# Folding the query and key weights of a self-attention as three split products instead of one float32 product

### What is the reference?

```python
x = x + _L0_xattn_ref(_layernorm(x), ctx_512, Wq, Wkv_expand, Wout)   # softmax over the context, then @ Wout.T
x = x + _L0_attn_ref(_layernorm(x), qkv, o_proj, gamma, beta)

def _L0_attn_ref(x, qkv, o_proj, gamma, beta):
    x_norm = (x - mu) / jnp.sqrt(var + EPS) * gamma + beta
    q = x_norm @ qkv[:, :KEY]
    k = x_norm @ qkv[:, KEY:2 * KEY]
    v = x_norm @ qkv[:, 2 * KEY:]
    scores = jnp.einsum('bsk,btk->bst', q, k) * scale
    ...
    return attn @ v @ o_proj + residual
```

### What does the change do?

The fold of Wqk is made with `three`, like the others: 48 fp32r matmuls instead of 16 float32 ones. For this the query and key weights, 128 x 4096, are split: the high part goes to QKH, the low part to QKL, which lies over the raw weights. VectorE splits the pieces of k = 0 (two copies and two subtractions of 128 x 512) between its softmax steps of groups 0 and 1. GpSimd splits the other three quarters (six copies and six subtractions of 128 x 512); its pieces wait for signals of VectorE's softmax (`lna_made`, `qk_split_first`, `p0_ready`). Its low part of Wout comes after these, and is cut in three: the first 512 columns follow at once, the next 1024 wait for `s0_ready` 3 (the shift of group 2), the last 512 for `p0_ready` 3 (the division of group 2). On TensorE the fold waits piece by piece for the split.

```diff
--- before.py
+++ after.py
@@ -183,6 +183,8 @@
         WQO = place("WQO", F32R, 8192, M + 16384)
         WQKVO = place("WQKVO", F32R, 8192, M + 24576)
 
+        QKH = place("QKH", F32R, 4096, M + 28672)
+        QKL = place("QKL", F32R, 4096, 11776)
         VOL = place("VOL", F32R, 4096, M + 7168)
         XF = place("XF", F32, 2048, M)
         TT = place("TT", F32, 2048, M + 2048)
@@ -296,6 +298,8 @@
         rates_made, lag_tiles, lag_tiles_rest = sem("rates_made"), sem("lag_tiles"), sem("lag_tiles_rest")
         rt_exp, masks_ready, chosen = sem("rt_exp"), sem("masks_ready"), sem("chosen")
         weights_summed, weights_ready = sem("weights_summed"), sem("weights_ready")
+        lna_made, qk_high_first, qk_split_first = sem("lna_made"), sem("qk_high_first"), sem("qk_split_first")
+        qk_high, qk_split = sem("qk_high"), sem("qk_split")
         vo_high, vo_low, xf_made = sem("vo_high"), sem("vo_low"), sem("xf_made")
         um_made, um_high, um_split = sem("um_made"), sem("um_high"), sem("um_split")
         silu_made, hs_high, hs_split, z_made, x_final = sem("silu_made"), sem("hs_high"), sem("hs_split"), sem("z_made"), sem("x_final")
@@ -573,19 +577,21 @@
                                              .rearrange("p b x -> p (b x)"), start=True, stop=True)
                     filled(("O", g, i), last)
 
-            def fold0(name, n, raw, loaded, k0=0, k1=KC):
+            def fold_qk(n, k0=0, k1=KC):
 
                 if k0 == 0:
-                    pe.wait_ge(loaded, 16)
-                    begin((name, n))
-                o = psum((name, n))
+                    begin(("Wqk", n))
+                o = psum(("Wqk", n))
                 for k in range(k0, k1):
-                    last = pe.matmul(o[:, :], raw[:, 512 * k + P * n:512 * k + P * (n + 1)],
-                                     raw[:, 2048 + 512 * k:2048 + 512 * (k + 1)], start=(k == 0), stop=(k == KC - 1))
+                    if n == 0 and k == 0:
+                        pe.wait_ge(qk_split_first, 2)
+                    elif n == 0:
+                        pe.wait_ge(qk_split, 2 * k)
+                    last = three(o[:, :], [w[:, 512 * k + P * n:512 * k + P * (n + 1)] for w in (QKH, QKL)],
+                                 [w[:, 2048 + 512 * k:2048 + 512 * (k + 1)] for w in (QKH, QKL)], k == 0, k == KC - 1)
                 if k1 == KC:
-                    filled((name, n), last)
-
-            fold_qk = lambda n, *part: fold0("Wqk", n, STG[:, 4096:8192], fold0_in[0], *part)
+                    filled(("Wqk", n), last)
+
             def fold_vo(n):
 
                 if n == 0:
@@ -1606,7 +1612,13 @@
             query_low(1)
 
             scales(0, 0, T, 1e-5)
-            link(dve.tensor_scalar(lna, rs[:, 0, :], HD0 ** -0.5, None, ALU.mult))
+            dve.tensor_scalar(lna, rs[:, 0, :], HD0 ** -0.5, None, ALU.mult).then_inc(lna_made, 1)
+            dve.wait_ge(lna_made, 1)
+
+            def first_low(i):
+                c = slice(2048 * i, 2048 * i + 512)
+                dve.wait_ge(qk_high_first, i + 1)
+                dve.tensor_tensor(QKL[:, c], STG[:, 4096:][:, c], QKH[:, c].bitcast(F32), ALU.subtract).then_inc(qk_split_first, 1)
 
             def mixer_rates():
                 dve.wait_ge(pool_step, 2)
@@ -1646,8 +1658,13 @@
                 low(w_[:, 1, n, :], (name, n), fold0_high, n + 1 + (KC if name == "Wvo" else 0), w_[:, 0, n, :])
 
             softmax0_shift(0)
+            dve.wait_ge(fold0_in[0], 16)
+            for at in (0, 2048):
+                dve.tensor_copy(QKH[:, at:at + 512], STG[:, 4096 + at:4608 + at]).then_inc(qk_high_first, 1)
+            first_low(0)
             softmax0_divide(0)
             softmax0_shift(1)
+            first_low(1)
             softmax0_divide(1)
             softmax0_shift(2)
             fold_low("Wqk", 0)
@@ -2094,8 +2111,40 @@
                 c = slice(512 * m, 512 * (m + 1))
                 pool.wait_ge(wq_high, m + 1)
                 low_rest(WQO[:, 2048:4096][:, c], STG[:, c], WQO[:, c]).then_inc(wq_split_rest, 1)
+            def qk_highs(k):
+                for at in (512 * k, 2048 + 512 * k):
+                    pool.tensor_copy(QKH[:, at:at + 512], STG[:, 4096 + at:4608 + at]).then_inc(qk_high, 1)
+
+            def qk_low(k, i):
+                at = 512 * k + 2048 * i
+                pool.wait_ge(qk_high, 2 * k + i - 1)
+                pool.tensor_tensor(QKL[:, at:at + 512], STG[:, 4096 + at:4608 + at], QKH[:, at:at + 512].bitcast(F32),
+                                   ALU.subtract).then_inc(qk_split, 1)
+
+            def wout_low(lo, hi):
+                return low_rest(WQO[:, 6144 + lo:6144 + hi], STG[:, 2048 + lo:2048 + hi], WQO[:, 4096 + lo:4096 + hi])
+
+            pool.wait_ge(fold0_in[0], 16)
+            pool.wait_ge(lna_made, 1)
+            qk_highs(1)
+            qk_low(1, 0)
+            pool.wait_ge(qk_split_first, 1)
+            qk_low(1, 1)
+            qk_highs(2)
+            pool.wait_ge(p0_ready, 1)
+            qk_low(2, 0)
+            qk_low(2, 1)
+            pool.wait_ge(qk_split_first, 2)
+            qk_highs(3)
+            qk_low(3, 0)
+            pool.wait_ge(p0_ready, 2)
+            qk_low(3, 1)
             pool.wait_ge(wout_high, 1)
-            low_rest(WQO[:, 6144:8192], STG[:, 2048:4096], WQO[:, 4096:6144]).then_inc(wout_split, 1)
+            wout_low(0, 512)
+            pool.wait_ge(s0_ready, 3)
+            wout_low(512, 1536)
+            pool.wait_ge(p0_ready, 3)
+            wout_low(1536, 2048).then_inc(wout_split, 1)
 
             pool.wait_ge(exp_made, 1)
             p_, q, w = sw[:, 0, :, :], sw[:, 2, :, :], lags_raw
```

### What did one profiled run look like?

One profiled execution on the slowest core, in us unless ns is written; L12 is line 12 of the kernel. 1 busy time (PEld: TensorE's weight loads), 2 busy tenths in 40 slices (PEclk: granted clock), 3 DMA queues, 4 the chain that ended last, 5 costly groups with the idle time before them and its releaser, 6 DMA issues.

```text
span 550.5 us, 7737 instructions
## 1 busy us (share of the span) xinstructions
PE 532.3 (97%) x2890; PEld 428.7 (78%) x2890; DVE 360.2 (65%) x710; ACT 281.3 (51%) x518; POOL 166.6 (30%) x200
## 2 busy tenths in 40 slices
PE   6999999999999999999999989989999999999997
PEld 3666787867788876788787778779987888878875
DVE  5888469878879985665574578779767353575400
ACT  5786623497855247554454463544245554763200
POOL 5213630503755033222121136200022433596000
PEclk9999999999999999999999999999999999999999
DMA  8504324260070304204020020301004341210011
GB/s 329 231 2 154 124 105 154 76 229 2 0 296 1 130 35 158 100 1 163 1 97 1 0 96 1 144 2 54 1 1 188 143 147 68 61 46 0 1 38 38
DMA packets 8100, 47.08 MB, mean 86 GB/s; under 512 B 896, under 2 KB 1280, under 8 KB 5120
## 3 DMA queue, kind: packets, MB, share of 16 engines
q1 hardware_dynamic: 8064, 46.59, 22.8%
HBM read 45.54 MB, written 1.05 MB: 85 GB/s over the span
## 4 chain that ended last, share of the span: by engine, by line
PE 71%; DVE 18%; ACT 7%; issue 2%; POOL 1%; DMA 1%; DVEq 0%; ACTq 0%
PE bank L486 13%; PE bank L488 12%; PE bank L487 12%; PE bank L583 2%; PE bank L498 2%; PE bank L824 2%; PE bank L865 2%; PE bank L1082 2%; PE bank L1080 2%; PE bank L1081 2%; PE bank L1049 2%; PE bank L1051 2%; PE bank L1050 2%; DVE CONST L1550 1%; PE bank L571 1%
## 5 line engine op out<-in xcount | busy, mean ns | idle before, releaser
L2166 POOL TENSOR_SCALAR PW<-PW,CONST 128x256 f32<-128x256 f32 x64 | 29.8, 479 | 115.2 <-DVE CONST L1923 106.9
L2087 POOL TENSOR_TENSOR RING<-STG,RING 128x512 fp32r<-128x512 f32 (+1 forms) x27 | 32.0, 1214 | 74.6 <-DVE NX L1576 40.3
L2022 DVE TENSOR_TENSOR STG<-STG,bank 128x512 f32<-128x512 f32 x33 | 22.5, 685 | 42.1 <-ACT STG L1482 42.1
L1414 ACT ACTIVATE PW<-bank,CONST 128x256 f32<-128x256 f32 x32 | 15.2, 474 | 46.8 <-DVE CONST L1905 46.7
L486 PE MATMUL bank<-XT,RING 128*128 128x512 f32 (+1 forms) x104 | 37.5, 360 | 0.2 <-issue 0.2
L487 PE MATMUL bank<-XT,RING 128*128 128x512 f32 (+1 forms) x104 | 37.1, 357 | 0.0
L488 PE MATMUL bank<-XT,RING 128*128 128x512 f32 (+1 forms) x104 | 37.1, 357 | 0.0
L1482 ACT ACTIVATE STG<-bank 128x512 f32<-128x512 f32 x33 | 19.7, 597 | 28.0 <-PE bank L488 14.7
L721 PE MATMUL bank<-FCT,XT 128*128 128x512 f32 x128 | 31.2, 396 | 0.4 <-DVE X L1723 0.2
L749 PE MATMUL bank<-PJT,HT 128*128 128x512 f32 x128 | 30.4, 394 | 0.9 <-ACT HB L1304 0.7
L486 PE MATMUL bank<-WO,CC 128*128 128x512 f32 x64 | 26.6, 416 | 2.3 <-DVE CC L1523 1.3
(11 more groups left out here) (330 smaller groups left out, 1616.8 us busy)
## 6 DMA issues: line engine op xcount, KB each, us to landing
STG<-in_queries SPq DMA_DIRECT2D x4, 2176.0 KB, 9.0
STG<-in_mlp SPq DMA_DIRECT2D x11, 704.0 KB, 4.2
STG<-in_values SPq DMA_DIRECT2D x4, 1280.0 KB, 6.3
STG<-in_fc SPq DMA_DIRECT2D x4, 1024.0 KB, 5.9
STG<-in_pj SPq DMA_DIRECT2D x4, 1024.0 KB, 4.9
STG<-in_fold_qk SPq DMA_DIRECT2D x1, 2048.0 KB, 9.8
STG<-in_fold_vo SPq DMA_DIRECT2D x1, 2048.0 KB, 7.4
WDF<-in_wd SPq DMA_DIRECT2D x2, 1024.0 KB, 7.4
```

What stands on the lines that cost most here:

```text
L2022: dve.tensor_tensor(hh[k % 2], sg[k % 2], bank[bank_of[x] + 1][:, :], ALU.mult).then_inc(*freed(x))
L2087: last = pool.tensor_tensor(dst[:, s], raw[:, s], high[:, s].bitcast(F32), ALU.subtract)
L2166: last = pool.tensor_scalar(pw[:, b % 4, i, :], pw[:, b % 4, i, :], mxs[:, u + 4 + i:u + 5 + i], 1.0, ALU.mult, ALU.mult)
```

### How long did it take before?

| | before |
|---|---|
| time, median of 3 (lowest to highest) | 552.73 us (552.39 to 553.16) |
| the profiled execution: time, span | 552.34 us, 550.5 us |
| TensorE busy | 532.3 us (97% of the span) |
| VectorE, ScalarE, GpSimd busy | 360.2, 281.3, 166.6 us |
| from 37.2 to 63.1 us: TensorE, VectorE, ScalarE, GpSimd busy, of 25.9 us | 25.90, 18.59, 20.45, 10.17 us |
| granted TensorE clock in that stretch | 1.00 of full speed |
| chain that ended last, by engine | PE 71%, DVE 18%, ACT 7% |

### What did the forecast say?

TensorE was taken to bound the stretch up to y0 (63.11 us); its 2.7 us saved become waiting for a late load, and with possible stretching of VectorE's division the sum is +0.3, giving 553.0 us, range 551.2 to 554.4.

### Faster or slower?

The kernel needs nearly the same time, 0.23% more.

| | before | changed |
|---|---|---|
| time, median of 20 | 552.25 us | 553.50 us |
| lowest to highest | 551.73 to 554.21 | 552.69 to 555.07 |
| span of the profiled execution | 550.5 us | 551.4 us |
| TensorE, GpSimd busy | 532.3, 166.6 us | 530.1, 176.0 us |
| y0 starts (chain of waits) | 63.11 us | 64.11 us |

The ratio is 1.0023 with a 95% interval of 1.0016 to 1.0030, which is 0.9 to 1.7 us slower. TensorE has 2.2 us less to do, and the kernel takes longer.

The account below looks back on a forecast made before the run.

Parts of the forecast that it names:

- forecast of no change: Whole kernel: 553.0 us, about +0.3 us taken together, range 551.2 to 554.4; chance of the same time 0.48.
- TensorE's saving: Fold on TensorE before y0: 16 float32 products at 0.86 us become three fp32r matmuls of 0.23 each, saving about 2.7 us.
- another path takes its place: Ahead of y0: GpSimd's held last piece ends at about 47.7 us, fold_vo's load lands at 55.2, ScalarE waits for it.
- From the landing to the start of y0: After 55.2 us: 6.95 us of ScalarE work, 0.6 for a copy, 0.7 for VectorE's low part; y0 at about 63.4.
- The rival, stretched softmax steps: VectorE's softmax: GpSimd's pieces stretch two steps by 0.8 us each, with the late load 554.6 us; chance of slower 0.25.
- load in time: Load of fold_vo ahead of y0: were it in time, TensorE's saving would come through, giving about 550.3 us.

### Why was the prediction right, and the one step that was too short?

**The main cause of the outcome.** The changed kernel is 0.23% slower (0.16 to 0.30), 1.25 us, mainly because the last pieces of Wout's low part on GpSimd wait for the softmax of group 2. They end 2.8 us later (47.9 us instead of 45.06), and the 2 MB load that may only then overwrite their source lands at 55.45 us. ScalarE, whose program has that wait ahead of its work on the last group, stands idle for 1.76 us, and the product with Wout ("y0") on which all the rest depends starts 0.9 us later, counted from the second block of query products. The remaining 0.36 us lie outside the profiled span: the measured time is 2.16 us longer than the span instead of 1.80, in all three kernels with the split and in neither of the two without it. What they are stays open. With these holds put into the kernel before, and nothing else of the change, it took 553.76 us against 552.13; with the changed kernel's load cut in two, so that ScalarE's first copy had its half in time, it took 551.71.

**The number: partly luck.** The forecast of no change was 553.0 us, 0.3 on top of 552.73, the median of three executions. The 20 executions beside the result gave 552.25 for the same kernel, and the change measured 1.25 us, not 0.3. Of the 0.95 us between the two, 0.6 is at y0 and 0.36 outside the span, where the forecast had nothing; the higher base hid half of it.

**TensorE's saving, forecast at 2.7 us: real, but a little less.** The forecast took 0.86 us for a float32 product and three times 0.23 for the split one. A run of four products went from 3.43 us (37.23 to 40.66) to 2.84 (44.93 to 47.77), not to the forecast 2.76, because the first matmul of a run takes 0.31 us and only the next ones 0.23. The fold is made in six such runs, of four, four, two, three, two and one product, so the 16 products took about 11.5 us instead of 13.76. That saves 2.2 us, and TensorE's busy time fell by as much. The starts of the runs and of what follows them, from TensorE's timelines, before and with the change:

```profile
37.23 3.60 PE L583 MATMUL bank<-STG 128*128 128x512 f32 x8
40.66 1.04 PE L559 MATMUL bank<-CONST,PR 128*128 128x128 f32 x8
...
44.93 0.48 PE L490 MATMUL bank<-QKH 128*128 128x512 f32 x1
...
47.77 1.04 PE L563 MATMUL bank<-CONST,PR 128*128 128x128 f32 x8
```

The Trainium skill, in "FP8 and Floating Point Precision" under "TensorE Precision Notes", says that a true float32 product takes four passes through the array; the trace agrees roughly, with 0.86 us for such a product against 0.23 for a single pass.

**That another path takes its place: right.** It was forecast that the last piece of Wout's low part would wait for the division of group 2, that its signal would come at 47.7 us, that the load would take 7.4 and land at 55.2, and that ScalarE would wait for it by 1.0 us. Measured were 47.9, 7.45, 55.45, and an idle time of 1.76 us: ScalarE was done with its earlier work at 53.72 instead of 54.18.

**From the landing to the start of y0: the step that was too short.** The forecast followed ScalarE's packed work (6.95 us; measured 6.71, from 55.48 to 62.19), then the first copy of the transposed output (0.6) and VectorE's low part (0.7), and had y0 at 63.4. By that route y0 could indeed have started at 63.42 (62.80, when VectorE begins, plus 0.62 for one of its four tiles). What was left out is TensorE's own work on the way: the transposes of the attention's output can't begin before ScalarE has made the first two of its four copies of it for the last group (61.45), they take 1.97 us, and the last of the fold's 16 products, 0.70 us, stands behind them in the program and ahead of y0. So y0 started at 64.11. Before the change the same two pieces of work lay in the same place; the forecast counted them as TensorE's own time and not as time behind the load. These 0.69 us are the gap between the forecast y0 and the measured one; the landing, 0.25 us later than forecast, was made good by ScalarE's work, 0.24 us shorter.

**The rival, stretched softmax steps: there, but small.** The forecast's way to end slower, at 554.6 us, was that GpSimd's pieces stretch two softmax steps by 0.8 us each. In the changed kernel one division took 1.37 us instead of 1.23, and the copy of Wout on ScalarE that follows came 0.15 us later, counted from the second block of query products (16.92 instead of 16.77). With Wout's low part made in one go after the split, VectorE's shift of group 2 went from 1.22 to 2.06 us, and the kernel took 552.15 us, against 551.71 with the holds kept and the load cut in two. The holds did what they could do for VectorE: between these two kernels, neither of which waits for the load, TensorE's wait for the softmax of the last group went from 1.03 to 0.64 us and y0 came 0.39 us earlier, though the intervals of their times overlap. The late load that the holds brought cost more.

**Where the rest of TensorE's saving stays even with the load in time.** The forecast had 550.3 us for a load in time, with the whole saving of 2.7. With the load cut in two the kernel took 551.71, and y0 came 0.84 us earlier than before the change, not 2.2. TensorE then waits 0.64 us for VectorE's softmax of the last group and 0.75 us for ScalarE's copies of the attention's output, which stand behind its second copy of loaded weights. It also begins the fold 0.10 us later. 2.2 less 1.39 and less 0.10 is 0.7, near the measured 0.84. In the kernel's time, the 0.36 us outside the span take back nearly half of the 0.84. The float32 fold had been filling in a stretch where ScalarE was busy for 20.45 and VectorE for 18.59 of 25.9 us. No run shows whether another order on ScalarE would bring the rest.

### What carries over to other kernels?

Before work is moved to an engine or held back for another one's sake, follow its last signal to the end: here that signal also gave a staging place back to a load, and the load had only 1.7 us to spare. Count behind a late arrival everything that can only run after it, on each engine, and not just the engine that waits. Where the late part is only half of a load's destination, cutting the load can take the wait away and leave the schedule alone, as it did here. And compare the spans as well as the times: of the 1.25 us lost here, 0.36 lay outside the profile, where no row can explain them.

### What did the runs show of the hardware?

VectorE's `tensor_tensor` on 128x1024 with both inputs in SBUF took 1.22 us alone and 2.06 beside GpSimd's subtractions of 128x512, in the kernel that makes Wout's low part in one go. Of its four subtractions (5.99 us together) only the one that started during VectorE's step was longer, 2.27 us; the others took their 1.28 to 1.29. Beside GpSimd's one-input casts VectorE's step took 1.37, but they overlapped only its first 0.30 us, so the price of a full overlap with casts is not shown. A `tensor_reduce` on the same tile kept its 1.22 us beside GpSimd. The Trainium skill, in "SBUF — State Buffer" under "Who interferes with whom", says that a VectorE instruction with two SBUF inputs contends with a GpSimd instruction that reads SBUF, and that `tensor_reduce` doesn't; the traces agree with both.

The load of 2 MB took 7.45 us in the profile of the changed kernel and 8.89 in that of the kernel with the holds alone, issued at nearly the same point of the program (48.0 and 47.0 us). What sets the difference is not shown, but a path that hangs on one load carries it.
